# Expert feed-forward: slots without padding, pieces added into per-tile accumulators in SBUF

## The edit

Slots ("pieces") are no longer padded: the items of all experts are laid end to end over FULL = 2T tiles of 128 rows, and each of the S = 2T + 7 pieces is the part of one tile that belongs to one expert. The number of pieces, and so of expert matmuls, stays 23 and 15. The output of a piece is added by VectorE into an accumulator in SBUF of the tile it lies in, whose number VectorE loads into a register; the sum round and the one-hot comparison run once for each tile, 16 and 8 times in place of 23 and 15, at step j for tile j-10. ScalarE zeroes the accumulators, and takes the copy of the turned product over from VectorE. The expert's register is loaded one step ahead. The tile's one-hot codes join the second routing table. A gather now waits for silu of six slots before, not for the high part of y. A piece's tile is its number minus its expert's.

```diff
-    XT_LEAD, HID_LAG, DOWN_LAG, SUM_LAG = 2, 1, 2, 3
+    XT_LEAD, HID_LAG, DOWN_LAG = 2, 1, 2
+    SPREAD_LAG, DONE_LAG, SUM_LAG = 1 + LAST_OF, DOWN_LAG + LAST_OF, 3 + LAST_OF   # LAST_OF = E - 1
-    STEPS = range(-XT_LEAD, S + SUM_LAG)
+    STEPS = range(-XT_LEAD, FULL + SUM_LAG)
...
# GpSimd
-                        pool.wait_ge(high_done, j)
+                pool.wait_ge(silu_done, j)
...
# ScalarE
+            for lo in range(0, FULL, TILES):
+                tiles = y_acc[:, lo:lo + TILES].rearrange("p t d -> p (t d)")
+                nc.scalar.activation(tiles, c.ident[:, 0:1].broadcast_to([P, TILES * D]), ACT.Copy, scale=0.0).then_inc(acc_done, 1)
...
+                    act.wait_ge(turn_ready, turned_at(j))
+                    nc.scalar.activation(turned[j % 3][:, at], p_turn[:, at], ACT.Copy).then_inc(turn_copied, 1)
...
-                done = j - DOWN_LAG
+                done = j - DONE_LAG
+                    act.wait_ge(acc_done, ZEROED + done + LAST_OF + 1)
-                    nc.scalar.activation(y_parts[done % SUM_RING][:, 0, :], p_y, ACT.Copy,
-                                         scale=weight_at[:, done:done + 1]).then_inc(high_done, 1)
+                    nc.scalar.activation(y_parts[done % SUM_RING][:, 0, :], y_acc[:, done, :], ACT.Copy).then_inc(high_done, 1)
...
# VectorE, routing
+            then(nc.vector.tensor_tensor(in_tile[:], ...))
+            nc.vector.tensor_tensor(late_values[:, :, 2 * PIECES:], in_tile[:], ...).then_inc(weights_ready, 1)
...
# VectorE, steps
-                    nc.vector.tensor_copy(turned[j % 3][:, at], p_turn[:, at]).then_inc(turn_copied, 1)
+                if 0 <= j - DOWN_LAG < S:
+                    tile = dve.value_load(piece[0:1, 1, j - DOWN_LAG:j - DOWN_LAG + 1], min_val=0, max_val=FULL - 1)
                 if 0 <= j < S:
                     dve.wait_ge(silu_done, j + 1)
...
                 done = j - DOWN_LAG
                 if 0 <= done < S:
+                    here = y_acc[:, bass.ds(tile, 1), :].rearrange("p a d -> p (a d)")
+                    dve.wait_ge(acc_done, ZEROED + done)
+                    dve.wait_ge(y_ready, done + 1)
+                    nc.vector.scalar_tensor_tensor(out=here, in0=p_y, scalar=weight_at[:, done:done + 1], in1=here,
+                                                   op0=ALU.mult, op1=ALU.add).then_inc(acc_done, 1)
+                done = j - DONE_LAG
+                if 0 <= done < FULL:
                     dve.wait_ge(high_done, done + 1)
...
+                    nc.vector.tensor_tensor(parts[:, 1, :], y_acc[:, done, :], parts[:, 0, :].bitcast(F32), ALU.subtract).then_inc(low_done, 1)
...
# TensorE
+            load_expert(0)
             for j in STEPS:
                 if 0 <= j < S:
-                    experts[j] = pe.value_load(expert[0:1, j:j + 1], min_val=0, max_val=E - 1)
...
+                    if j + 1 < S:
+                        load_expert(j + 1)
...
-                        pe.wait_ge(low_done, done)
+                        pe.wait_ge(acc_done, ZEROED + done)
...
-                if added >= 0:
+                if 0 <= added < FULL:
```

More of the change, by code:

```diff
@@ L457, in feed_forward @@
     ITEMS = T * TOP
-    CODES = S + S % 2
+    FULL = TOP * T
+    PIECES = S + S % 2
+    LAST_OF = E - 1
+    LATE = 2 * PIECES + FULL
+    ZEROED = FULL // TILES
     AHEAD = 6
@@ L476, in feed_forward @@
         x_table = x_rows[1:, :].rearrange("(p t) d -> p t d", t=T)
-        xnt = s.sb("xnt", [P, T * P])
+        xnt = c.both[:, TILES:TILES + T, :].rearrange("p t d -> p (t d)")
+        y_acc = c.both[:, 0:FULL, :]
         best = s.sb("best", [P, T, 8])
@@ L486, in feed_forward @@
         before, ones = s.sb("before", [P, P], F32R), s.sb("ones", [P, P], F32R)
-        padded_count = s.sb("padded_count", [P, E + 1])
-        minus_round = s.sb("minus_round", [P, E + 1])
-        bases = s.sb("bases", [P, E + 1])
+        no_counts = s.sb("no_counts", [P, E - 1])
+        bases = s.sb("bases", [P, E])
+        starts = s.sb("starts", [1, E - 1])
+        first_piece = s.sb("first_piece", [1, E - 1])
         place_of = s.sb("place_of", [P, T, E])
@@ L494, in feed_forward @@
         minus_low = s.sb("minus_low", [P, T, TOP])
-        in_slot = s.sb("in_slot", [P, ITEMS, CODES])
-        slot_value = s.sb("slot_value", [P, ITEMS, CODES], F32R)
+        in_tile = s.sb("in_tile", [P, ITEMS, FULL])
+        piece_value = s.sb("piece_value", [P, ITEMS, PIECES], F32R)
         at_row = s.sb("at_row", [P, ITEMS, P], F32R)
+        piece_code = s.sb("piece_code", [P, T, TOP])
+        in_piece = s.sb("in_piece", [P, ITEMS, PIECES])
         weight_parts = s.sb("weight_parts", [P, 2, ITEMS], F32R)
-        slot_weight = s.sb("slot_weight", [P, ITEMS, 2, CODES], F32R)
-        token_at = s.sb("token_at", [P, CODES])
-        weight_at = s.sb("weight_at", [P, CODES])
+        late_values = s.sb("late_values", [P, ITEMS, LATE], F32R)
+        token_at = s.sb("token_at", [P, FULL])
+        weight_at = s.sb("weight_at", [P, PIECES])
         token_codes = c.token_codes[T]
@@ L505, in feed_forward @@
         y_parts = [s.sb(f"y_parts{u}", [P, 2, D], F32R) for u in range(SUM_RING)]
[L506 to L510, removed]
+        x_index = s.sb("x_index", [P, PIECES], I32)
+        begun = s.sb("begun", [1, S, E - 1])
+        whose = s.sb("whose", [1, 2, S])
+        piece = s.sb("piece", [1, 2, S], I32)
         x_slot = s.sb("x_slot", [P, S, D])
+        y_sum = [x_slot[:, u * HALF:(u + 1) * HALF, :].rearrange("p t d -> p (t d)") for u in range(2)]
         hid = padded.hid
@@ L534, in feed_forward @@
         index_ready = sem("index_ready")
-        expert_ready = sem("expert_ready")
+        piece_ready = sem("piece_ready")
         x_stored = sem("x_stored")
@@ L542, in feed_forward @@
         turn_copied = sem("turn_copied")
+        acc_done = sem("acc_done")
         y_ready = sem("y_ready")
@@ L558, in feed_forward @@
         x_added = sem("x_added")
-        next_shifted = sem("next_shifted")
-        stored = sem("stored")
+        if next_norm is not None:
+            next_shifted = sem("next_shifted")
+        if out is not None:
+            stored = sem("stored")
         def turns(j):
@@ L599, in _ @@
                 gather(j)
-            for j in range(S):
-                if j + AHEAD < S:
-                    if j:
-                        pool.wait_ge(high_done, j)
-                    gather(j + AHEAD)
+            for j in range(S - AHEAD):
+                if j:
+                    pool.wait_ge(silu_done, j)
+                gather(j + AHEAD)
         @block.scalar
@@ L616, in _ @@
                 padded.zero_by_scalar(pads_zeroed)
+            act.wait_ge(x_stored, 32)
+            act.wait_ge(xnt_ready, 2)
+            act.wait_ge(scores_ready, 2)
+            for lo in range(0, FULL, TILES):
+                tiles = y_acc[:, lo:lo + TILES].rearrange("p t d -> p (t d)")
+                nc.scalar.activation(tiles, c.ident[:, 0:1].broadcast_to([P, TILES * D]), ACT.Copy, scale=0.0).then_inc(acc_done, 1)
             for j in STEPS:
@@ L621, in _ @@
                     nc.scalar.activation(hid[j % HID_RING][:, 0:HID], p_gate[j % 2][:, 0:HID], ACT.Silu).then_inc(silu_done, 1)
-                x = j + XT_LEAD
-                if x < S:
-                    act.wait_ge(turn_copied, turned_at(j))
-                    nc.scalar.activation(x_parts[x % 3][:, 0, :], turned[j % 3][:, HID_PAD:], ACT.Copy).then_inc(x_high, 1)
-                done = j - DOWN_LAG
[L627 to L630, removed]
+                hidden, x = turns(j)
+                if hidden or x:
+                    act.wait_ge(turn_ready, turned_at(j))
+                    at = slice(0 if hidden else HID_PAD, HID_PAD + P if x else HID_PAD)
+                    nc.scalar.activation(turned[j % 3][:, at], p_turn[:, at], ACT.Copy).then_inc(turn_copied, 1)
+                if x:
+                    act.wait_ge(turn_copied, turned_at(j))
+                    nc.scalar.activation(x_parts[(j + XT_LEAD) % 3][:, 0, :], turned[j % 3][:, HID_PAD:], ACT.Copy).then_inc(x_high, 1)
+                done = j - DONE_LAG
+                if 0 <= done < FULL:
+                    act.wait_ge(acc_done, ZEROED + done + LAST_OF + 1)
                     if done >= SUM_RING:
                         act.wait_ge(summed, done - SUM_RING + 1)
-                    nc.scalar.activation(y_parts[done % SUM_RING][:, 0, :], p_y, ACT.Copy,
-                                         scale=weight_at[:, done:done + 1]).then_inc(high_done, 1)
-            act.wait_ge(summed, S)
+                    nc.scalar.activation(y_parts[done % SUM_RING][:, 0, :], y_acc[:, done, :], ACT.Copy).then_inc(high_done, 1)
+            act.wait_ge(summed, FULL)
             nc.scalar.activation(y_sum[0][:], sum_half(0), ACT.Copy).then_inc(sum_copied[0], 1)
@@ L657, in split_weights @@
```

(74 more changed lines are left out.)

## The program it belongs to

```python
def ffn(x, Wg, W1, W2, W3):          # D=128, H=352, E=8 experts, top 2
    xt = x.reshape(B * S, D)
    scores = xt @ Wg.T
    topk_scores, topk_idx = top_k(scores, 2)
    gate = silu(einsum('td,ehd->teh', xt, W1))
    up = einsum('td,ehd->teh', xt, W2)
    y = einsum('teh,edh->ted', gate * up, W3)
    w = einsum('tke,tk->te', one_hot(topk_idx, E), topk_scores)
    return einsum('te,ted->td', w, y).reshape(B, S, D)

x = x + linear_attention(layernorm(x))
x = x + ffn(layernorm(x))            # first feed-forward, 8 tiles of 128 tokens on each core
x = x + softmax_attention(layernorm(x))
x = x + ffn(layernorm(x))            # second feed-forward, 4 tiles on each core
```

## Baseline

| what | before |
|---|---|
| time, median of 3 (lowest, highest) | 332.94 us (332.31 to 333.28) |
| profiled execution: its time, its span | 333.07 us, 331.3 us (core 5) |
| TensorE, VectorE, ScalarE, GpSimd busy | 90%, 70%, 49%, 17% |
| 62 to 118 us (first feed-forward, full steps) | TensorE 56.00 of 56.00 us, VectorE 44.64, ScalarE 19.61, granted clock 1.00 |
| 292 to 318 us (second feed-forward, full steps) | TensorE 25.90 of 26.00 us, VectorE 20.76, ScalarE 10.32, granted clock 1.00 |
| ScalarE: silu; copy of 128x128 from SBUF | 464 ns; 311 ns |
| VectorE: product of gate and up; low part of x; low part of y from PSUM | 510 ns; 291 ns; 351 ns |
| VectorE in the routing of the first stage: last weight split | 49.87 to 52.36 us |

### Its profile

How to read it: one execution, slowest core, us unless ns; L and a number is a source line. 1 busy time by engine, 2 the same in 40 slices (tenths; PEclk the granted TensorE clock), 3 DMA queues, 4 the chain that set the end, 5 groups by cost and what they waited for, 6 DMA issues and landing times. The chain is left out here.

```text
span 331.3 us, 5807 instructions; the slowest of 8 cores (326.6 to 331.3 us)
## 1 busy us (share of the span) xinstructions
PE 298.3 (90%) x1956; PEld 224.3 (68%) x1956; DVE 232.9 (70%) x603; ACT 162.8 (49%) x337; POOL 55.7 (17%) x73
## 2 busy tenths in 40 slices
PE   7687997999999994877999999999999976899994
PEld 3463584999999982544667666666666543799993
DVE  3558966887778766398988787898960355488782
ACT  2137951333333324488657767676678430234331
POOL 0400026222333000108001103000000003433200
PEclk9799555899999999699999999999999969599998
DMA  7981002010104000003000200200000000311500
GB/s 187 316 303 43 24 8 48 11 25 26 23 18 24 10 2 0 0 1 66 1 0 2 63 2 2 48 19 2 0 2 0 3 32 16 40 19 26 24 2 32
DMA packets 4125, 12.15 MB, mean 37 GB/s; under 512 B 1057, under 2 KB 1698, under 8 KB 3842
## 3 DMA queue, kind: packets, MB, share of 16 engines
q1 hardware_dynamic: 2882, 9.30, 9.6%
q0 software_dynamic: 1216, 2.49, 6.0%
HBM read 9.16 MB, written 1.05 MB: 31 GB/s over the span
## 5 line engine op out<-in xcount | busy, mean ns | idle before, releaser
L1168 DVE TENSOR_REDUCE s_row_max<-s_bank 128x1 f32<-128x512 f32 x128 | 80.6, 683 | 14.0 <-PE s_bank L1297 13.9
L1107 ACT ACTIVATE s_prob<-s_bank 128x512 f32<-128x512 f32 x128 | 69.0, 607 | 30.4 <-PE s_bank L1325 29.7
L1325 PE MATMUL s_bank<-s_q_st,k_pad 128*128 128x256 f32 x256 | 55.2, 305 | 0.8 <-ACT s_whole L1094 0.6
L1325 PEld LDWEIGHTS s_bank<-s_q_st,k_pad 128*128 128x128 f32 x256 | 42.9, 189 | 18.1 <-ACT s_prob L1107 8.9
L1297 PE MATMUL s_bank<-k_pad,s_q_st 128*128 128x512 f32 x128 | 52.4, 422 | 1.9 <-DVE s_row_max L1168 1.5
L593 POOL DMA_INDIRECT f_x_slot<-x_rows,f_x_index x38 | 36.7, 965 | 100.8 <-ACT f_y_parts L633 53.9
L743 DVE COPY f_turned<-f_bank 128x512 f32<-128x512 f32 (+2 forms) x44 | 27.2, 618 | 28.8 <-PE f_bank L832 26.8
L818 PE MATMUL f_bank<-w_high,f_x_parts 128*128 x152 | 40.7, 352 | 1.2 <-issue 0.7
L621 ACT ACTIVATE hid<-f_bank 128x352 f32<-128x352 f32 x38 | 17.6, 464 | 42.2 <-PE f_bank L818 42.0
L851 PE MATMUL f_bank<-f_spread,f_y_parts 128*128 128x512 f32 (+1 forms) x152 | 37.8, 370 | 0.5 <-DVE f_y_parts L757 0.5
L1338 PE MATMUL s_bank<-s_prob,v_all 128*32 128x256 f32 x512 | 34.3, 385 | 0.4 <-ACT s_prob L1107 0.4
(11 more groups left out here) (158 smaller groups left out, 375.3 us busy)
## 6 DMA issues: line engine op xcount, KB each, us to landing
w_in<-in_w_in SPq DMA_DIRECT2D x2, 1408.0 KB, 13.5
w_out<-in_w_out SPq DMA_DIRECT2D x2, 768.0 KB
k_pad<-s_k_st SPq DMA_DIRECT2D x12, 128.0 KB, 2.4
pack_b<-in_pack_b SPq DMA_DIRECT2D x1, 777.0 KB
f_x_slot<-x_rows,f_x_index POOLq DMA_INDIRECT x38, 2.9
x<-in_x SPq DMA_DIRECT2D x2, 256.0 KB, 4.6
x_rows<-xn SPq DMA_DIRECT2D x2, 256.0 KB, 3.2
pack_first<-in_pack_first SPq DMA_DIRECT2D x1, 320.0 KB, 4.2
```

The lines of the kernel that those rows point to most:

```text
L1107: nc.scalar.activation(prob[n % (2 * GH)][:].rearrange("p a q -> p (a q)"), e_bank(n)[:], ACT.Exp, scale=SCALE).then_inc(exp_done, 1)
L1168: nc.vector.reduce_max(row_max[u % 2][:, t, h, half:half + 1], p_s[n % RING][:], AX_X).then_inc(max_done, 1)
L1325: last = nc.tensor.matmul(e_bank(n)[:, a * UQ:(a + 1) * UQ], k_pad[g % 2][h][:, first:first + P], q_st[g][:, at:at + UQ], start=True, stop ...
```

## Measured

Run time went down by 2.4%.

The changed kernel takes 0.9761 of the time of the kernel before (95% interval 0.9724 to 0.9798), which is 325 us beside 333 us: 8.0 us less. Run again beside the experiments it gave 0.976 (0.968 to 0.984). Executions in which one die ran at a lower clock are left out of the ratios. The profiled execution took 325.66 us, with a span of 323.9 us on core 7.

What follows compares the result with a forecast made beforehand. TensorE, busy in every microsecond of full steps, bounds both feed-forwards. Removed sum rounds give 6.5 and 3.4 us, starts roughly cancel, 0.5 us comes off for ScalarE and VectorE: net 9.5 us, 323.4 us, range 320.5 to 328 us.

Steps and rivals of the forecast that it cites:

- the sum round taken out of seven steps of each stage: Steps 3 to 9, both stages: without their sum round they fall to about 2.1 us, gaining 6.5 and 3.4 us.
- The relief of VectorE and the earlier gathers: Steps 3 to 9: the 0.69 us copy leaves VectorE; neither this nor earlier gathers was given a gain.
- VectorE's register load hides: VectorE in each step: its register load should hide under the 0.75 us comparison or the wait for silu.
- the ring over ScalarE and VectorE: Steps from 10 on: silu to high y, 2.4 us with handing over, fits under 2.99 us and just touches 2.55 us.
- the 0.5 us taken off for it: Steps from 10 on: 0.5 us deducted from the gain because the ScalarE and VectorE work just touches 2.55 us.
- The rival: All 38 steps: register load or its address stops VectorE over 1 us each; about 336 us; chance 0.04 for slower.
- The expert's register loaded a step ahead gives back a few tenths: Cold start of each stage: loading the expert's register a step ahead may give back a few tenths of a us.
- The start of the second stage loses 0.2 us: Second stage, ahead of the row index: two more VectorE operations cost 0.2 us.

## Afterwards

### Why the prediction was right, and where a step of it was wrong

**The gain is the sum round taken out of seven steps of each stage: right, and the main cause.** The forecast was that TensorE has no idle time in the steps, so that a step without its one-hot sum round is shorter by just that round. Steps without it took 2.08 us in both stages, those with it 3.02 and 2.55 us. With dummy rounds of the same shape put back into the seven steps of each stage, and all else of the change left in, the kernel took 1.0037 of the time before in place of 0.976: 9.2 us came back (about 3 us either way), which is the whole gain of 8.0 us within the noise. The rounds were put at 6.5 and 3.4 us; the steps that held them shrank by 5.9 us (0.84 us a round) and 3.1 us, so these terms were 0.6 and 0.3 us too large. In the first stage not every light step came down to 2.08 us: one of the seven took 2.4 us and another 2.2 us.

**The relief of VectorE and the earlier gathers get no term: right for VectorE as far as the total shows, wrong for the gathers.** With the dummy rounds in, VectorE was as light as in the changed kernel (210 us busy in both) and the time was that of the kernel before. But TensorE did have idle time in the last three steps of the second stage: before the change it waited there for the rows of the last slots, and these steps took 8.5 us (median of the cores) where they take 7.6 us after it, and 7.6 us also with the dummy rounds in. This 0.9 us is not the sum rounds. The gathers themselves landed later than before (median 6.8 us in place of 4.0 us on core 0), so the earlier issue is the likely reason; no run changed it alone.

**VectorE's register load hides, and the ring over ScalarE and VectorE just fits: right, and the 0.5 us taken off for it was not lost.** Full steps of the second stage take 2.55 us as before. In the first they take 3.02 us beside 2.99 us, 0.2 us over twelve steps. The rival was a VectorE held up by its register loads, which would set the step and bring the time to 336 us. It did not come true: in 34 us of full steps of the first stage (84 to 118 us, core 7) VectorE idled 11 us waiting for others. In the chain that ended last only the register operation that forms the accumulator's address shows, in the last pieces of the second stage, with less than 0.1 us a piece.

**The expert's register loaded a step ahead gives back a few tenths: wrong.** This step failed. The first load stood behind TensorE's wait for the split weights and in front of its first turn of x, where nothing covers it: that turn began 1.03 us after the last split, where it had begun 0.10 us after it. With this one load moved ahead of the wait the gap was 0.06 us, and the time from the rank matmul to the first silu fell from 19.6 to 18.6 us. Before the change the same load stood behind the first turns, and ran while the turned rows were copied and split; the first expert matmul then began 0.36 us after its operand was ready (53.90 to 54.26 us), and after the change 0.14 us (54.99 to 55.13 us). So the few tenths came (0.2 us), and 0.9 us was paid for them. The rest of the later start is the last weight split: it ended 14.7 us after the rank matmul in place of 14.2 us (medians), where 0.2 us had been put. The load is a TENSOR_LOAD in the trace; its record lasts 0.49 us here and 0.30 us at the median of the 38 loads, and the register operations behind it make up the rest. The Trainium skill, page "DMA: Bandwidth & Descriptors", section "Latency and other measured facts", puts the floor of a `tensor_load` at about 600 ns; the records here are shorter, and the measurement decides.

**The start of the second stage loses 0.2 us: the wrong cause, and too small.** Rank to first silu took 13.85 us in place of 12.7 us. The forecast counted two more VectorE operations ahead of the row index; the change adds one there and removes one, and the first gather was issued 5.8 us after the rank matmul both before and after (medians). What it left out is what the new layout does to the gathers. A piece can be short anywhere, while padded slots are short only at the end of an expert, and every unfilled row is read from the same row of the table. The second gather of the stage had 107 to 128 filled rows before and has 4 to 37 now, and the second turn of x, which waits for it, came 1.85 to 3.5 us after the first where it had come 1.0 to 1.6 us after it. With the unfilled rows pointed at different rows, at the price of one more VectorE operation (the first gather was issued 0.2 us later), it came 1.3 to 1.5 us after the first and the start took 12.9 us. The time of the whole kernel did not change with it (0.977 of the time before, beside 0.976).

**The steps of the second stage gained more than the rounds.** First to last silu shrank by 4.65 us. The rounds are 3.1 us of it and the last three steps 0.9 us. About half a microsecond is left, and it lies in the first three steps (7.1 to 6.7 us). It goes with the later start: in the start the granted clock is at 0.50 (1.2 GHz), on core 7 from 274 to 284 us, after TensorE had waited for its first rows; it is at 1.00 (2.4 GHz) from 286 us on. After the first silu the clock stayed low for 2.6 us (median), where it had for 3.9 us before. Pauses of unknown cause fall into the same steps on some cores, so this link is read from the traces and not shown. The first three steps of the first stage gained 0.5 us too, without less time at the low clock; that stays open.

**The sum.** Forecast 9.5 us, measured 8.0 us. By the medians the steps gave 10.95 us where 9.9 us were forecast: 9.0 us by the rounds, 0.9 us by the last three steps, and the rest in the first three steps of each stage. The two starts cost 2.55 us where the forecast had them about even (0.4 us of VectorE work against a few tenths given back), the end of the first stage cost 0.2 us, and the 0.5 us taken off for the ring was not lost. So the main term was nearly its forecast size, but the total came as near as it did partly by luck: the starts cost about 2.5 us more than forecast, and gains without a term and a reserve that was not needed made up for some of it.

### What to carry to other kernels

On an engine that is busy in every microsecond of a loop, work taken out was worth nearly its full length here (9.0 of 9.9 us), and dummy work of the same shape put back showed it in one run. Look at the last steps of the loop and at other cores too before you say that the engine never waits. A register load that is moved "ahead" must also land ahead of the last wait; look for what covers it, not for how early it stands in the program. Unused entries of an index list are not free: pointed at one row they made gathers slow, and spread over different rows they did not, though the whole kernel gained nothing measurable by it.

### What the runs showed of the hardware that was not expected

Reading one row of a DRAM table many times in an indirect DMA is slow. In the kernel before, a packet of 4096 bytes, which holds eight rows, took 0.23 to 0.25 us in a gather of 128 different rows, and 1.3 us (first stage) and 1.9 us (second) in one in which all 128 entries named row 0. With different rows in the unused entries it took 0.17 to 0.24 us however many entries were used, the share of the queue fell from 6.7% to 2.7%, and the second stage's landings from a median of 6.8 us (core 0) to 2.5 us (core 4). The Trainium skill, page "HBM Reference", section "Latency", gives 0.2 us for an access on average and 2 us at high load. The slow packets hold eight accesses each, so they cannot be set against these figures directly; no run here shows the length of one access.

A register load of TensorE in the open cost about 0.9 to 1.0 us (1.03 us from the last weight split to the first turn, 0.06 us with the load moved). Of this the load's own record is 0.49 us, and 0.30 us at the median of all 38.

In the second or third step of the second stage, on some cores of the kernels with the new layout, some microseconds can pass between the recorded end of the last matmul of a step and the silu that waits for it: 3.3 us on core 3 of the kernel with the unfilled rows spread, where the semaphore between the two was raised only 0.03 us before the silu. No run here says what delayed it. A similar gap of the kernel before, 3.15 us between its first two silus of the second stage on core 7, is another matter: TensorE worked through most of it at a granted clock of 0.50, and its last matmul ended just before the silu.
